# Folding the output projection of a gated delta recurrence into its value projection

**Profile.** How to read it: one execution, slowest core, us unless ns; L and a number is a source line. 1 busy time by engine, 2 the same in 40 slices (tenths; PEclk the granted TensorE clock), 3 DMA queues, 4 the chain that set the end, 5 groups by cost and what they waited for, 6 DMA issues and landing times.

```text
span 360.7 us, 8231 instructions
## 1 busy us (share of the span) xinstructions
PE 251.7 (70%) x2214; PEld 232.8 (65%) x2215; DVE 262.3 (73%) x1025; ACT 211.3 (59%) x743; POOL 175.7 (49%) x247
## 2 busy tenths in 40 slices
PE   1306269599666225999999999853129999999970
PEld 0105158499555224889999998742129999989970
DVE  6999996466999960156868769998706877878770
ACT  1146773288799643246778677754326666666630
POOL 9946662490158100013566658888701455454551
PEclk9755555599999855599988989995558999999995
DMA  7300000000000500000010080131432333333300
GB/s 211 84 15 1 0 0 3 0 1 3 0 0 3 195 40 0 2 2 2 3 60 31 32 292 32 63 117 45 163 107 81 93 92 107 84 103 88 102 27 0
DMA packets 15974, 20.57 MB, mean 57 GB/s; under 512 B 3376, under 2 KB 13876, under 8 KB 15680
## 3 DMA queue, kind: packets, MB, share of 16 engines
q1 hardware_dynamic: 12576, 13.23, 12.7%
q0 software_dynamic: 2784, 6.37, 5.1%
q10 hardware_dynamic: 576, 0.53, 0.5%
HBM read 12.56 MB, written 8.01 MB: 57 GB/s over the span
## 4 chain that ended last, share of the span: by engine, by line
DVE 42%; PE 33%; issue 10%; ACT 4%; DVEq 4%; DMA 3%; SPq 2%; POOL 0%; ACTq 0%
DVE h_all L861 6%; DVE h_all L1215 4%; DVE work L989 3%; DVE work L993 3%; PE bank L1433 3%; DVE h_all L1243 2%; DVE work L975 2%; PE bank L1348 2%; PE bank L1349 2%; PE bank L1476 2%; PE bank L1313 2%; PE bank L1552 2%; PE bank L1440 2%; PE bank L1423 2%; PE bank L1490 2%
## 5 line engine op out<-in xcount | busy, mean ns | idle before, releaser
L571 POOL DMA_INDIRECT out<-h_all,vb_all x39 | 38.1, 978 | 54.2 <-DVE h_all L1236 52.7
L1562 PE MATMUL bank<-m_all,h_all 128*128 x312 | 42.6, 280 | 2.4 <-ACT h_all L812 1.2
L1552 PE MATMUL bank<-vb_all,rk_all 128*128 128x128 f32 x312 | 42.7, 282 | 0.0
L1215 DVE TENSOR_SCALAR h_all<-bank,c 128x128 f32<-128x128 f32 x78 | 23.9, 347 | 25.0 <-PE bank L1552 18.9
L1562 PEld LDWEIGHTS bank<-m_all,h_all 128*128 128x128 f32 x312 | 38.5, 194 | 4.3 <-issue 4.2
L1552 PEld LDWEIGHTS bank<-vb_all,rk_all 128*128 128x128 f32 x312 | 39.5, 199 | 0.0
L537 POOL TENSOR_TENSOR ring<-ring,mods 128x256 f32<-128x256 f32 x16 | 11.6, 725 | 50.0 <-DVE ring L1034 50.0
L554 POOL DMA_INDIRECT bucket<-work,slot_i x32 | 31.7, 990 | 7.6 <-issue 6.0
L1017 DVE TENSOR_TENSOR ring<-vb_all,bank 128x256 f32<-128x256 f32 x16 | 6.6, 414 | 35.4 <-PE bank L1433 35.4
L802 ACT ACTIVATE rk_all<-rkT_all 128x512 f32 x39 | 24.4, 631 | 8.9 <-issue 8.9
L812 ACT ACTIVATE h_all<-bank,c 128x128 f32<-128x128 f32 x78 | 24.3, 365 | 6.5 <-issue 3.6
(11 more groups left out here) (252 smaller groups left out, 923.8 us busy)
## 6 DMA issues: line engine op xcount, KB each, us to landing
vb_all<-bucket SPq DMA_DIRECT2D x39, 130.0 KB, 2.1
x_all<-x SPq DMA_DIRECT2D x8, 256.0 KB, 5.3
rkT_all<-w_t SPq DMA_DIRECT2D x1, 2048.0 KB, 7.8
m_all<-w_t SPq DMA_DIRECT2D x1, 2048.0 KB, 8.4
bucket<-blank SPq DMA_DIRECT2D x5, 130.0 KB
out<-h_all,vb_all POOLq DMA_INDIRECT x39, 2.2
bucket<-blank ACTq DMA_DIRECT2D x4, 130.0 KB
bucket<-work,slot_i POOLq DMA_INDIRECT x32, 2.6
```

The costliest lines, as they stand in the source:

```text
L571: pool.indirect_dma_start(out=out_rows, out_offset=bass.IndirectOffsetOnAxis(ap=tile_rows[u][:, COL_ID:COL_ID + 1].bitcast(U32), axis=0), ...
L1215: ins = dve.tensor_scalar(hidT[u % 2][:, c * P:(c + 1) * P], bank[2 + u % 2][:, c * P:(c + 1) * P], c1[:, c:][:, bass.ds(e // P, 1)], 0.0, ...
L1552: ins = pe.matmul(bank[2 + 2 * half + u % 2][:, at * P:(at + 1) * P], w1_tile[:, u % 4, c * P:(c + 1) * P], zT[u % 2], start=True, stop=True)
L1562: ins = pe.matmul(bank[6 + u % 2][:, 0:D], hidT[u % 2][:, c * P:(c + 1) * P], w2_rows[:, c * D:][:, bass.ds(e, D)], start=(c == 0), stop=( ...
```

**Starting point.**

| what | value |
|---|---|
| time, median of 3 runs | 360.79 us (358.49 to 362.28) |
| span of the profiled execution | 360.7 us |
| TensorE matmul busy | 251.7 us, 70% |
| VectorE busy | 262.3 us, 73% |
| ScalarE busy | 211.3 us, 59% |
| GpSimd busy | 175.7 us, 49% |
| chain that ended last | VectorE 42%, TensorE 33%, issue 10% |
| mean granted TensorE clock | 0.809 |

**Task.**

```python
h = _layernorm(x) * (1 + ca) + sa
# attention of h, per chunk i of tokens; rk and wk are normalised rows of h
v = (h @ W_write.T) * beta
v_i = A @ v                                  # A inverts a unit lower triangle
wkcd_i = A @ (wk * beta * exp(dec))
v_new = v_i - wkcd_i @ S
o_i   = (rk_i * exp(dec_i)) @ S + attn @ v_new
S     = S * exp(dec_i[-1]) + (wk_i * dw).T @ v_new
...
attn_out = h + (o * gate) @ W_out.T          # gate: one number per token
x = x + ga * attn_out
h = _layernorm(x) * (1 + cb) + sb            # then routing and the experts
```

**Change tried.** The product of the value projection and the output projection, `W_write.T @ (W_out.T * ga)`, is made once per sequence (`w_vo`), so that v, `v_new` and the state live in the output space. The chunk's output is then the attention output itself: `y_of` writes it with tokens on the partitions into bank 1, from where VectorE adds it to x. The product with `W_out` and the copy `oT` go; `y_of(n)` stands where `o_t(n)` stood in TensorE's list, and waits for VectorE's `x_after(n - 1)`, which reads bank 1.

```diff
+            pe.matmul(bank[7][:, 0:B * D], w_write_sb[:], w_out_ga[:].rearrange("p b d -> p (b d)"), start=True,
+                      stop=True).then_inc(s_vop, 1)
...
             dve.tensor_tensor(beta_n, beta, nrm[:], ALU.mult)
+            dve.wait_ge(s_vop, 1)
+            dve.tensor_copy(w_vo[:], bank[7][:, 0:B * D].rearrange("p (b d) -> p b d", b=B)).then_inc(s_vo, 1)
...
-                    ins = pe.matmul(bank[2 + q][:, b * P:(b + 1) * P], rkT(n, b), w_write_sb[:], start=True, stop=True)
+                    ins = pe.matmul(bank[2 + q][:, b * P:(b + 1) * P], rkT(n, b), w_vo[:, b, :], start=True, stop=True)
...
-            def oT_copy(n):
-                act.wait_ge(s_oTp, n + 1)
-                if n >= 1:
-                    act.wait_ge(s_y, n)
-                act.activation(oT[:], bank[1][:, 0:2 * P].rearrange("p (b w) -> p b w", b=B),
-                               ACT.Copy).then_inc(s_oT, 1)
...
-            def o_t(n):
+            def y_of(n):
                 if n >= 1:
-                    pe.wait_ge(s_oT, n)
+                    pe.wait_ge(s_xa, n)
                 for b in range(B):
                     t = 2 * n + b
                     dst = bank[1][:, b * P:(b + 1) * P]
-                    pe.matmul(dst, S[:, n % 2, b, :], reT_all[:, t, :], start=True, stop=False)
-                    ins = pe.matmul(dst, vn[:, n % 2, b, :], attnT_all[:, t, :], start=False, stop=True)
-                ins.then_inc(s_oTp, 1)
-
-            def y_of(n):
-                pe.wait_ge(s_oT, n + 1)
-                if n >= 1:
-                    pe.wait_ge(s_xa, n)
-                for b in range(B):
-                    ins = pe.matmul(bank[2][:, b * P:(b + 1) * P], oT[:, b, :], w_out_ga[:, b, :], start=True, stop=True)
+                    pe.matmul(dst, reT_all[:, t, :], S[:, n % 2, b, :], start=True, stop=False)
+                    ins = pe.matmul(dst, attnT_all[:, t, :], vn[:, n % 2, b, :], start=False, stop=True)
                 ins.then_inc(s_y, 1)
...
-                if 1 <= n < NCH + 1:
-                    y_of(n - 1)
                 if 0 <= n < NCH:
                     k_v(n)
                 if -1 <= n < NCH - 1:
                     u_w(n + 1)
                 if 0 <= n < NCH:
-                    o_t(n)
+                    y_of(n)
```

More of the change, by code:

```diff
@@ L35, with build @@
 FAR = 1.0e30
-def build(nc, x, c_t, wmod, w_write_t, w_gates_t, w_out_t, dt_bias, a_log,
+def build(nc, x, c_t, wmod, w_write, w_gates_t, w_out_t, dt_bias, a_log,
           cent_t, ln_g_t, ln_b_t, w1_t, b1_t, w2_t, b2, out):
@@ L112, in build @@
         vn = ring[:, 512:1024].rearrange("p (r b d) -> p r b d", r=2, b=B)
-        oT = ring[:, 1024:1280].rearrange("p (b d) -> p b d", b=B)
         xn2 = ring[:, 1280:1792].rearrange("p (r b d) -> p r b d", r=2, b=B)
@@ L162, in build @@
         w_out_ga = sb("w_out_ga", [P, B, D])
+        w_vo = sb("w_vo", [P, B, D])
         cent_sb = sb("cent_sb", [P, E])
@@ L235, in build @@
         s_nega = sem("exp_a_log_done")
+        s_vop = sem("write_out_product_in_psum")
+        s_vo = sem("write_out_product_done")
         s_ends = sem("region_ends_done")
@@ L281, in build @@
         s_S = sem("state")
-        s_oTp = sem("oT_in_psum")
-        s_oT = sem("oT_copied")
         s_y = sem("attention_out_in_psum")
@@ L392, in _ @@
                     sp.dma_start(mod_in, wmod).then_inc(s_wmod, 16)
-            for dst, src in ((w_write_sb[:], w_write_t), (w_gates_sb[:], w_gates_t), (w_out_sb[:], w_out_t),
+            for dst, src in ((w_write_sb[:], w_write), (w_gates_sb[:], w_gates_t), (w_out_sb[:], w_out_t),
                              (cent_sb[:], cent_t), (ln_g_sb[:], ln_g_t), (ln_b_sb[:], ln_b_t),
@@ L405, in _ @@
             sp.dma_start(w2_sb[:], w2_t).then_inc(s_w2in, 16)
-            sp.wait_ge(s_oTp, NCH)
+            sp.wait_ge(s_y, NCH)
             sp.dma_start(b2_bc, b2.partition_broadcast(P)).then_inc(s_b2, 16)
@@ L775, in _ @@
                     u_w_copy(n + 1)
-                if 0 <= n < NCH:
-                    oT_copy(n)
                 if 1 <= n < NCH + 1:
@@ L1064, in x_after @@
                     t = 2 * n + b
-                    ins = dve.scalar_tensor_tensor(x_all[:, t, :], bank[2][:, b * P:(b + 1) * P], gate[:, t:t + 1],
+                    ins = dve.scalar_tensor_tensor(x_all[:, t, :], bank[1][:, b * P:(b + 1) * P], gate[:, t:t + 1],
                                                    x_all[:, t, :], ALU.mult, ALU.add)
@@ L1332, in _ @@
             pe.wait_ge(s_dt, 1)
+            pe.wait_ge(s_vo, 1)
             for n in range(NCH):
@@ L1587, in _ @@
                 down(k, k, ex.at(k - K_LOOP))
-INPUTS = ("x", "c_t", "wmod", "w_write_t", "w_gates_t", "w_out_t", "dt_bias", "a_log", "cent_t", "ln_g_t", "ln_b_t",
+INPUTS = ("x", "c_t", "wmod", "w_write", "w_gates_t", "w_out_t", "dt_bias", "a_log", "cent_t", "ln_g_t", "ln_b_t",
           "w1_t", "b1_t", "w2_t", "b2")
@@ L1604 @@
         "wmod": a["L0_wmod"],
-        "w_write_t": a["L0_attn_W_write"].T,
+        "w_write": a["L0_attn_W_write"],
         "w_gates_t": np.concatenate([a["L0_attn_W_gate"], a["L0_attn_W_beta"], a["L0_attn_W_alpha"]]).T,
```

**Effect.** Run time went up by 10.7%.

The changed kernel takes 400.18 us (398.37 to 402.9, four runs) against 360.88 us (the median of the kernel before with a fourth run), a ratio of 1.1075 (95% interval 1.1022 to 1.1128): slower by 39 us. The forecast was slower, 381 us, with a range of 372 to 392; the time lies above the range. The profiled execution took 399.15 us with a span of 397.4 us. In every execution of which both are known the span is 1.7 to 2.1 us shorter than the time, so the span of 360.7 us of the kernel before belongs to an execution of about 362.4 us (an estimate), one of its slowest: the two spans differ by 36.7 us where the medians differ by 39.3.

The account below looks back on a forecast made before the run. VectorE was taken to pace late chunks and TensorE some middle ones; the new wait puts both lists end to end. Late 5.2, chunk 11 2.3, middle 11.2, chunk 3 1.3 make 20 us more: 381 us, range 372 to 392.

Parts of the forecast that it names:

- one wait: In the recurrence, y_of(n) waits for x_after(n-1), near the end of VectorE's list, putting the engines' work end to end.
- the term for the clock: No amount in the sum; a TensorE that idles more may get a lower clock, so the range leans up.
- The sum of 20 us: Recurrence: late chunks 5.2, chunk 11 2.3, middle chunks 11.2, chunk 3 about 1.3, chunks 0 to 2 nothing.
- the order: TensorE's and VectorE's lists, side by side before, run end to end in the recurrence: 20 us slower.
- the seven middle chunks: Affinities start 2.1 us later, about 1 where TensorE sets the pace; mean 1.6 a chunk, 11.2 us in all.
- The three late chunks: Each about 6.9 us for 5.19, 1.7 more, as y_of follows x_after; 5.2 us together.
- chunk 11: A chunk with the late list but still with a join: 2.3 us more.
- chunk 3: The chunk ahead of the middle ones in the recurrence: about 1.3 us more.
- The first three chunks: Chunks 0 to 2 of the recurrence: no added time.
- The strongest way to a faster kernel: x_after ends before TensorE reaches y_of; 0.72 us returns in about ten TensorE-paced chunks, 354 us; faster by over 1%: 0.05.

**Why the prediction was wrong.**

The prediction said that the kernel gets slower because the products of a chunk's output now wait for VectorE's `x_after` of the chunk before, so that the two engines' lists run end to end. It put 20 us on that, and for a lower clock it had no term in its sum, only the upper part of its range, 11 us up to 392. The kernel became 39 us slower, 400.18 us.

**The main cause is the one that was forecast: one wait.** With nothing changed but the bank of the output, so that `y_of` waits for the row update of two chunks before, the time is 361.73 us, within 1% of the 360.65 us that the kernel before took in the same rounds. With nothing but that wait added to the kernel before, the time is 391.49 us (two runs). The new operands and the setup product are not what costs.

**The step that failed is the term for the clock.** The sum of 20 us took every TensorE duration as it was in the chunks before, at almost full speed (0.93 over chunks 3 to 14). In fact the granted clock fell to 0.67 over these chunks, with four of them wholly at the lower of its two levels (0.50, 1.2 GHz). The chunks 3 to 14, from `v_new` to `v_new`:

| kernel | chunks 3 to 14 | granted clock |
|---|---|---|
| before | 72.08 us | 0.93 |
| before, with the wait alone | 100.86 us | 0.83 |
| changed | 107.36 us | 0.67 |
| changed, output in two banks | 70.94 us | 0.95 |
| changed, TensorE's idle time filled with useless products | 92.06 us | 0.98 |

The lines for the first and the last two kernels, in the order of the table:

```profile
163.83:235.91 72.08, 69.28 (x698) 66.14 (x696) 59.36 (x311) 52.69 (x179) 47.63 (x67) 0.93 0.18 64
```

```profile
163.62:234.56 70.94, 63.39 (x646) 57.90 (x644) 59.35 (x311) 48.43 (x167) 47.84 (x67) 0.95 0.18 65
```

```profile
164.18:256.24 92.06, 86.16 (x863) 81.48 (x862) 59.53 (x311) 49.35 (x170) 48.63 (x68) 0.98 0.15 52
```

So the loss of 35.28 us in these chunks splits into about 20 us for the order at nearly full clock (92.06 - 72.08 = 19.98; 21.12 against the kernel with two banks), for which the forecast had 20.0, and about 15 us for the clock (107.36 - 92.06 = 15.30). Both are differences of single profiled executions. Outside these chunks the span grew by 1.4 us more. The clock is not a second, separate cause: it follows the wait, since it stands at 0.95 where the wait is taken away and at 0.98 where the idle time that the wait makes is filled. But the amount of idle time alone does not tell the clock: over these chunks TensorE was not busy for 21.0 us in the kernel with the wait alone (0.83) and for 16.9 us in the changed one (0.67). What in TensorE's activity decides it is open.

**Why the clock costs so much here.** TensorE's turn, from `y_of` to the next `v_new`, is now on the path from end to end, so at half the clock all of it gets longer: 7.33 us in chunk 5 of the changed kernel, 4.14 in the same chunk at full clock with the idle time filled. The rest of TensorE's list still runs beside VectorE's, and a low clock that falls there need not cost anything. In the last of the late chunks, granted 0.77, the first products (line 1436) took 1.22 us for 0.71 in the chunk before, but TensorE still idled 1.05 us for `x_after`, ran `y_of` at full speed, and the chunk took 6.58 us, no longer than the 6.59 to 6.63 with the idle time filled:

```profile
265.81 1.22 PE L1436 MATMUL bank<-ring,kd_all 128*128 128x128 f32 x4 [0.16 <-DVE ring L1010]
...
269.65 0.49 PE L1446 MATMUL bank<-ring,h_all 128*128 128x128 f32 x2 [1.05 <-DVE x_all L1058]
```

The Trainium skill's page "TensorE: Matmul & The Clock Gate" tells in its section "A second HAM failure mode: psum-queue depth-cycling" of another kernel, in bf16, in which frequent short idle times of TensorE between groups of matmuls make the clock swing between its two levels. The trace agrees: TensorE idled 1.17 us and 1.86 us before `y_of` in chunks 3 and 4, and the chunks 3 to 6 were granted 1.00, 0.71, 0.50 and 0.69.

```profile
167.80 0.49 PE L1446 MATMUL bank<-ring,h_all 128*128 128x128 f32 x2 [1.17 <-DVE x_all L1058]
...
175.78 0.49 PE L1446 MATMUL bank<-ring,h_all 128*128 128x128 f32 x2 [1.86 <-DVE x_all L1058]
```

**The order itself was priced well, its sum partly by luck.** With TensorE's idle time filled, the seven middle chunks took 1.61 us more each than before, for 1.6 forecast. The three late chunks took 4.4 us more together for 5.2, chunk 11 ahead of them 2.5 for 2.3, and chunk 3 1.8 for 1.3: these misses cancel. In the changed kernel the late chunks, forecast at 6.9 us, took 6.58, 6.71 and 6.58. The first three chunks were put at no change and came to 15.72 us for 15.73, but by luck: chunks 1 and 2 grew by 0.6 us each, and chunk 0 was 1.2 us shorter at a clock of 0.70 for 0.54.

**The removed work was worth nothing that shows.** The strongest way to a faster kernel was put at 354 us, by 0.72 us a chunk from the product that goes. Even without the wait (361.73 us) no gain shows. In that kernel a late chunk takes 5.18 us, against 5.19 before: VectorE sets it, and TensorE's shorter list only idles more. Its timed runs were 0.5% longer than those of the kernel before; what makes up for the work that went is open.

**With the wait, the removed work may even have been missed.** The kernel with the wait alone, which still does the output product, is about 9 us faster than the full change (391.49 against 400.18 us), and its clock over chunks 3 to 14 is 0.83 against 0.67. That fits the clock as the reason, since the useless products had the same effect, but the product was not put back by itself.

**What to carry to other kernels.**

When a product's output moves to another buffer, look at who reads that buffer and where in the reader's list that stands: a matmul that waits for the end of the other engine's list for the chunk before makes two lists that ran side by side run one after the other, and a second PSUM bank takes that away. The Trainium skill's page "Perfetto Trace Analysis" advises, under "Matmuls", to rotate independent groups of matmuls through different PSUM banks; here this was worth 38 us (400.18 to 361.73). And an estimate for a change that adds idle time to TensorE is made twice, at both levels of its clock, with all TensorE work that comes onto the path: here that part of a middle chunk was 4.14 us at 1.00 and 7.33 us at 0.50.

**What the runs showed of the hardware.**

The clock fell although TensorE was busy most of the time: in chunk 3 it was busy 5.76 of 7.29 us at a granted 1.00, and two chunks later it was granted 0.50. With the useless products it was busy 7.51 of 7.65 us in chunk 3 and stayed at 1.00, as it did up to chunk 9 (0.97 and 0.81 in chunks 10 and 11, then 1.00). So adding 117 matmuls that nobody reads made a kernel 17 us faster (400.18 to 383.26 us).
